# The last tile of a down projection in a gated cross-attention and expert block: 48 rows or all 128

## What was changed

The down products of the last tile read all 128 partitions of `h` and of the weights. The partitions of `h[:, 5, :]` are set to zero by GpSimd once, before any hidden units are written there; VectorE, which still writes 48 of them for each expert, waits for that before its first write. The other tiles' products are as before.

```diff
+        rest_zeroed = sem("rest_zeroed")
...
             def down(n, batches):
                 e, m = divmod(n, M6)
-                r = ROWS[m]
...
                 for b in batches:
-                    pe.matmul(yb[e % 2][b][0:L, 0:D], h[r, m, b * L:(b + 1) * L],
-                              raws[e][r, GUW + m * D:GUW + (m + 1) * D],
+                    pe.matmul(yb[e % 2][b][0:L, 0:D], h[:, m, b * L:(b + 1) * L],
+                              raws[e][:, GUW + m * D:GUW + (m + 1) * D],
                               start=(m == 0), stop=(m == MT)).then_inc(down_mm, 1)
...
                     dve.wait_ge(up_mm, e * MT + m + 1 - TOKENS)
+                if n == MT:
+                    dve.wait_ge(rest_zeroed, 1)
...
             ffn_rstd(1)
+            pool.wait_ge(wo_done, B)
+            pool.memset(h[:, MT, :], 0.0).then_inc(rest_zeroed, 1)
             pool.wait_ge(route, 2)
```

## What the kernel has to compute

```
# x: (16, 112, 256); context: (16, 375, 256)
x = x + tanh(g_xattn) * cross_attention(context, layernorm(x))
x = x + tanh(g_ffn) * ffn(layernorm(x))

def ffn(xf):                                  # hidden width 256, inner width I = 688
    scores = softmax(xf @ gate_w.T)           # 4 routed experts, the best 2 kept: comb
    g = silu(einsum('nh,eih->eni', xf, eg))
    u = einsum('nh,eih->eni', xf, eu)
    y_exp = einsum('eni,ehi->enh', g * u, ed) # the down projection
    y = einsum('enh,ne->nh', y_exp, comb)
    return y + silu(xf @ sg.T) * (xf @ su.T) @ sd.T    # a shared expert
```

## Baseline

| what | value |
|---|---|
| time, median of 3 runs (lowest to highest) | 195.93 us (195.82 to 196.0) |
| the profiled execution's own time | 195.76 us |
| its span, slowest core (all cores) | 193.9 us (192.1 to 193.9) |
| granted TensorE clock, mean, slowest core (all cores) | 1.000 (0.978 to 1.000) |
| TensorE busy | 181.9 us, 94% of the span |
| VectorE busy | 107.1 us, 55% |
| ScalarE busy | 89.4 us, 46% |
| GpSimd busy | 51.7 us, 27% |
| share of TensorE in the chain of waits | 89% |
| line 671 (down) in TensorE's busy time | 30.3 us, 120 entries |
| line 652 (gate and up) in TensorE's busy time | 40.2 us, 188 entries |

### Profiler output for the unedited kernel

The page is one execution under the profiler, slowest core; times in us unless marked ns, Lnnn a source line. Parts: engine busy times, 40 slices in busy tenths (PEclk is TensorE's granted clock), DMA queues, the critical chain, the costliest instruction groups (busy, mean ns, idle before and its releaser), DMA issues.

```text
span 193.9 us, 3029 instructions; the slowest of 8 cores (192.1 to 193.9 us)
## 1 busy us (share of the span) xinstructions
PE 181.9 (94%) x1124; PEld 151.1 (78%) x1124; DVE 107.1 (55%) x241; ACT 89.4 (46%) x195; POOL 51.7 (27%) x64
## 2 busy tenths in 40 slices
PE   6349997999999999999999999899999999999993
PEld 6248884987778888879787796388899899898881
DVE  6688997599888777656845834231422311312321
ACT  3223899965799668663856734130111112011110
POOL 1357254861587413112442221003000000000000
PEclk9999999999999999999999999999999999999999
DMA  2798160019402930000000001899930000000001
GB/s 67 189 268 308 44 203 0 2 38 269 149 3 53 274 134 0 3 0 0 0 3 2 5 0 45 279 292 329 299 128 0 3 0 0 0 0 3 0 0 47
DMA packets 10378, 16.68 MB, mean 86 GB/s; under 512 B 1230, under 2 KB 8316, under 8 KB 10364
## 3 DMA queue, kind: packets, MB, share of 16 engines
q1 hardware_dynamic: 10364, 16.49, 28.0%
HBM read 16.26 MB, written 0.23 MB: 85 GB/s over the span
## 4 chain that ended last, share of the span: by engine, by line
PE 89%; DVE 3%; DMA 3%; ACT 3%; SPq 1%; issue 0%
PE bank L652 19%; PE bank L671 14%; PE bank L518 8%; PE bank L393 7%; PE bank L492 7%; PE bank L347 6%; PE bank L348 5%; PE bank L349 5%; PE bank L476 4%; PE bank L616 4%; PE bank L477 4%; PE bank L402 3%; DMA x<-in_x 3%; DVE rows L906 2%; ACT keys L732 2%; PE bank L362 1%
## 5 line engine op out<-in xcount | busy, mean ns | idle before, releaser
L652 PE MATMUL bank<-xnT,raw 128*128 128x224 f32 (+1 forms) x188 | 40.2, 355 | 0.0
L652 PEld LDWEIGHTS bank<-xnT,raw 128*128 128x128 f32 (+1 forms) x188 | 34.9, 189 | 2.8 <-issue 1.4
L1169 DVE TENSOR_TENSOR h<-bank,sl 128x224 f32<-128x224 f32 (+1 forms) x26 | 10.2, 392 | 44.2 <-PE bank L652 36.0
L1240 POOL TENSOR_SCALAR prob<-prob,rinv 112x487 f32<-112x487 f32 x32 | 22.0, 699 | 42.2 <-DVE rinv L979 42.2
L858 ACT ACTIVATE sl<-bank 128x224 f32<-128x224 f32 (+1 forms) x26 | 9.3, 356 | 49.5 <-PE bank L652 49.5
L671 PE MATMUL bank<-raw,h 128*112 128x256 f32 (+1 forms) x120 | 30.3, 382 | 0.0
L761 ACT ACTIVATE prob<-bank,nmax 112x487 f32<-112x487 f32 x32 | 21.1, 664 | 15.2 <-DVE nmax L972 15.2
L671 PEld LDWEIGHTS bank<-raw,h 128*112 128x112 f32 (+1 forms) x120 | 20.8, 176 | 4.5 <-issue 1.5
L942 DVE TENSOR_TENSOR keys<-bank,keys 64x488 fp32r<-64x488 f32 x32 | 21.2, 663 | 1.7 <-ACT keys L732 1.2
L972 DVE TENSOR_REDUCE nmax<-bank 112x1 f32<-112x487 f32 x32 | 19.7, 655 | 2.0 <-PE bank L477 1.9
L732 ACT ACTIVATE keys<-bank 64x488 fp32r<-64x488 f32 x32 | 18.3, 570 | 3.8 <-PE bank L402 3.2
(11 more groups left out here) (114 smaller groups left out, 277.0 us busy)
## 6 DMA issues: line engine op xcount, KB each, us to landing
raw<-in_gate_upT SPq DMA_DIRECT2D x5, 1392.0 KB, 8.8
raw<-in_downT SPq DMA_DIRECT2D x5, 640.0 KB, 9.5
raw<-in_wkv SPq DMA_DIRECT2D x4, 256.0 KB, 7.1
wq<-in_wq SPq DMA_DIRECT2D x1, 1024.0 KB, 10.2
raw<-in_wkv SPq DMA_DIRECT2D x2, 512.0 KB, 10.6
raw<-in_wo SPq DMA_DIRECT2D x1, 1024.0 KB, 7.1
ctx_raw<-in_ctx SPq DMA_DIRECT2D x6, 125.0 KB
raw<-in_downT SPq DMA_DIRECT2D x10, 64.0 KB, 10.8
```

Source lines behind the costliest of these rows:

```text
L652: mm = pe.matmul(to[n % 2][0:width, 0:N], w[:, c * GU + at:c * GU + at + width], xnT[:, c, :], start=(c == 0), stop=(c == C - 1))
L1240: pool.tensor_scalar(prob[:, n % 4, 0:SK], prob[:, n % 4, 0:SK], rinv[:, n:n + 1], 1.0, ALU.mult, ALU.mult).then_inc(normed, 1)
```

## Expected

The prediction took TensorE to bound the expert part, with other engines' work hidden behind it. Savings of 5 x 0.18 + 4 x 0.20 = 1.7 us led to a forecast of 194.2 us, range 193.9 to 194.8 us.

## On the chip

The kernel now needs 0.77% less time.

| what | before | after |
|---|---|---|
| median of all runs of the comparison | 196.01 us | 194.56 us |
| ratio after / before, 95% interval | | 0.9923 [0.9906, 0.9939] |
| the profiled execution's own time | 195.76 us | 195.66 us |
| its span, slowest core (all cores) | 193.9 us (192.1 to 193.9) | 193.9 us (190.9 to 193.9) |
| median span of the 8 cores | 193.7 us | 192.1 us |

The kernel became faster by 0.77%, 1.5 us of 196.0; the interval reaches from 1.2 to 1.8 us. Three of the twelve runs before and two of the twelve after took over 213 us with some cores at a lower granted clock; the ratio is taken without them, and without them the medians are 195.93 and 194.27 us, 1.7 us apart.

The account below looks back on a forecast made before the run.

Parts of the forecast that it names:

- TensorE sets the end in the expert part: Expert part, chain of waits at lines 652 and 671: only TensorE's pace or waits count; other engines' work hides behind it.
- five entries of 0.18 us and four exits of 0.20 us: Passages into and out of the last tile's 48-row products: five experts enter, nothing follows the last; 1.7 us saved.
- TensorE emptying before the form of the stationary tile changes: At the 48-row products: the next weight load can't hide behind the running product, idling about 0.3 us each time.
- Other loads run on without a gap: Weight loads other than the five idle at line 671 and four at line 652 were said to show no wait.
- The extra rows cost nothing: Last tile's down products: 128 rows take no longer than 48, as both move the same 256 columns.
- The GpSimd fill stays off the path: Added fill near 120.5 us, beside VectorE's normalisation: result wanted about ten microseconds later, so no delay even if both slow somewhat.
- the 1.58 us: Slack claimed after VectorE's normalisation, before VectorE's next piece, beside the added GpSimd fill.
- The other side: Rival at the last tile: change of bank and weight tile costs the time; fill disturbs VectorE, 196.2 us; no separate chance.

## Afterwards

### Why the prediction was right

The main cause, stated outright: the last tile's 48 rows put its down product into half of TensorE's rows, and TensorE pauses when it goes from products over 128 rows to one that fits in half of its rows, and again on the way back. The pair of such products took 1.04 us where an ordinary pair takes 0.86, and the group after it 1.71 us where an ordinary one takes 1.51. The change has the last tile's down products read all 128 partitions, so the pauses are gone, and the kernel's time went from 196.01 to 194.56 us, ratio 0.9923 [0.9906, 0.9939].

- *TensorE sets the end in the expert part, and whatever it saves shows in the time.* Held: from the first down product to the last it was 60.6 to 60.7 us on the eight cores and is 59.0 us on each of them now, and the tail behind it, two VectorE instructions of 0.92 us together on core 7, stayed the same.
- *The sum is five entries of 0.18 us and four exits of 0.20 us, 1.7 us.* Held in the trace: 60.7 less 59.0 us on core 7 is 1.7 us. The measured gain is 1.5 us with an interval from 1.2 to 1.8 us, so 1.7 us is within it; the time, 194.56 us, came 0.36 us above the point forecast of 194.2 us and inside the range. The medians of the runs that the ratio goes by, 195.93 and 194.27 us, are 1.7 us apart, and the second lies within 0.1 us of the forecast.
- *The pause comes from TensorE emptying before the form of the stationary tile changes, so that the next weight load can't hide.* The runs bear out what triggers it, piece by piece. With the fill added but 48 rows kept, the ratio was 1.0006 [0.9975, 1.0037]: the fill gives nothing. With 112 rows it was 0.9897 [0.9853, 0.9941] and the pair took 0.87 us: going from 128 rows to 112 costs nothing. With 64 rows at partitions 64 to 127 it was 1.0006 [0.9988, 1.0025], and with 64 rows at partitions 0 to 63 it was 1.0002 [0.9987, 1.0017]: either half brings the pause back. That the load no longer hides is seen: before, the first short product's load waited for 0.28 us and began with its product at 151.23 us, and after the change it begins 0.19 us ahead. Five loads waited so at the down products and four at the gate and up products, and after the change none does. That the engine empties first is argued from this and not seen directly. The Trainium skill, "TensorEngine Tiling (Array Packing)", section "Key Properties", states that changing the tiling mode, not just the tile, drains TensorE. Its section "Available Configurations" lists tiles of 64 rows as modes beside the full 128. If the products over 48 or 64 rows run in such a mode, the trace agrees with both: the four entries of one short pair started at 151.23, 151.54, 151.76 and 151.97 us. The second still comes about 0.1 us late, then they follow at the ordinary 0.22 us, though the pair changes from one batch element to the next: only the change of form costs time.
- *Other loads run on without a gap.* This reading of the kernel before was wrong, though the forecast didn't use it. Twelve loads of the shared expert's token products (line 616) also waited by 0.25 us each, before and after the change alike, beside products of 512 columns (598 ns each) whose form doesn't change. So an idle weight load is no sign of a change of form by itself; the longer pair and the longer group behind it are.
- *The extra rows cost nothing, as columns set the duration.* Held: the products over 128 rows take 379 ns each, like those over 112 rows; the short ones take 376 ns at the least and 399 ns in the mean, which has the pause in it. Even the load of 48 rows had taken 172 ns against 177 ns for 128 rows, so the short tile had saved 5 ns for each load, about 0.1 us in 20 loads, and these were hidden. The Trainium skill, "TensorE: Matmul & The Clock Gate", section "LDWEIGHTS (loading the stationary operand)", has the load's time depend on its columns and not on its rows. By that rule, too, the trace agrees, to 5 ns of 177.
- *The GpSimd fill stays off the path.* Held: 0.28 us of GpSimd at 120.29 us, VectorE's instruction beside it at 0.41 us as before, and the first use at 130.37 us. The slack beside it was misread, though: the 1.58 us are VectorE's own wait for TensorE to transpose what the normalisation had just written. In the kernel before, the normalisation ends at 120.91 us and TensorE, busy with token products, comes to those transposes at 122.26 us, so the slack was 1.35 us; from there on this work lies on the chain of waits.
- *The other side: the 0.18 and 0.20 us belong to the change of expert, and nothing is saved.* Refuted by a kernel in which each expert's third tile was cut to 48 rows too. The long pair of 1.04 us appeared in the middle of each routed expert, and the time rose to 1.012 [1.0059, 1.0181] of the kernel before; six more passages of 0.38 us, 2.3 us, had been forecast, which is that ratio, and the trace shows 2.2 us.

The profiled execution after the change has a slowest core no shorter than before, 193.9 us. On that core the issue of a context load took 4.97 us in the first 20 us, the key weights behind it came late, and the first down product began 1.7 us later than on core 7; the median core went from 193.7 to 192.1 us. Going by the slowest span of a single profile would have hidden the gain.

### What to carry to other kernels

When a contraction doesn't divide by 128, compare the time of the short last tile's product, and of the product after it, with their neighbours of the same columns. If the short tile fits in half of the rows and stands between full ones, widen it to the full 128: here that cost nothing in duration and took away about 0.38 us for each passage there and back, and 112 rows did as well. The rows added must hold zeros in one operand and finite values in the other, and a fill made once is enough where nothing else writes them. Expect it to pay only where TensorE is the chain of waits, as it was here.

### What the runs showed of the hardware

- A pair of products over 112 rows among products over 128 costs no pause (0.87 us), while one over 64 or 48 rows costs 0.18 us on the way in (1.04 us against 0.86) and 0.18 to 0.20 us on the way out (a group of four entries 0.94 us against 0.76, of eight 1.71 against 1.51). What decides is whether the rows fit in a half, as far as 48, 64, 112 and 128 rows show it; numbers between 64 and 112, and below 48, weren't tried.
- Where the 64 rows lie made no difference: 1.0002 of the time before with partitions 0 to 63, and 1.0006 with 64 to 127.
- At a granted clock of 0.81 the pair over 64 rows took 1.25 us against 1.05, a pause of 0.20 us where it was 0.18 at 1.00.
- A weight load also waits beside long products of one form: by 0.25 us each beside products of 512 columns.
